# A written-out first projection, two beats fewer from scores to experts, and fewer turns of a shared PSUM bank

## What was changed

Batch 0's key, query and value projections leave the beat loop and become `project_first`, with loads of their own, DMAs of the query parts from ScalarE's queue, and a rest that VectorE takes straight from PSUM. Batch 1 and later keep the loop, at earlier beats. From scores to experts the stages lie closer: scores at beat 3 (4 before), hidden at 11 (13), out at 16 (18). The router's sum and the combination of the weights move from VectorE to GpSimd, the split of the maxima too; the copy of V moves to ScalarE and its bias is folded into the output bias by one matmul with `Wo`. `misc` is taken in eight places a batch: context and shift1 share one, weights and shift0 another, and V goes to the rotating banks. For the last gates, half of the rests of the activations go to VectorE. Clears of buffers and the splits of the weights are spread over other beats and engines.

```diff
-STATS, IN_T, PROJECT, STACK, LOAD_CTX = -6, -5, -3, -3, -5
-MAXIMA, SHIFTS, SCORES, VALUES, V_AT = 0, (2, 4), 4, 5, 2
-HEADS, CONTEXT, RESIDUAL, X2_T, ROUTER, RANKED, COMBINED = 8, 9, 9, 10, 11, 12, 12
-HIDDEN, DOWN, BIAS2, OUT = 13, 14, 15, 18
+STATS, NORM, IN_T, PROJECT, STACK, LOAD_CTX, ADD_BIAS = -10, -9, -8, -6, -5, -9, -6
+MAXIMA, SHIFTS, SCORES, VALUES = 0, (2, 4), 3, 4
+HEADS, CONTEXT, X2_T, ROUTER, COMBINED = 7, 8, 9, 9, 10
+HIDDEN, DOWN, BIAS2, OUT = 11, 12, 14, 16
-SPLITS, SPLIT_HI_FROM, SPLIT_LO_FROM = 4, 0, 3
-BIAS_SUM = 2
-BUSY_START, BUSY_BEAT = 16, 4
+SPLITS, SPLIT_HI_FROM, SPLIT_LO_FROM = 4, 4, 5
+BIAS_SUM, FOLD_BIAS = range(1, 5), 5
+BUSY_IDENT, BUSY_LOADS, BUSY_NORM, BUSY_BEATS = 4, 2, 2, (6, 3)
...
+            def combine_weights(b):
...
+                pool.wait_ge(pexp_ready, NT * b.n + NT)
+                pool.tensor_tensor(rsum_e[:, :], psum_e[:, :], minus_one[:, :], ALU.pow).then_inc(rsum_ready, 1)
+                pool.wait_ge(chosen_ready, b.n + 1)
+                for k in range(2):
+                    last = pool.tensor_tensor(pick[:, k, :, :], chosen[:, k, :, :], pexp[:, :, :], ALU.mult)
...
+            def project_first():
+                pe.wait_ge(c0_loaded, 16)
+                for t in range(NT):
+                    last = transpose(misc[:, t * P:(t + 1) * P], c_cur[:, 0, t, :])
+                last.then_inc(c0T_ps, 1)
...
+                pe.matmul(s_bank[0][:, 0, :], wk_grouped[:, :], inT[:, 0, 1, :], start=True, stop=True)\
+                  .then_inc(k0_ps, 1)
+                keep_busy(o_bank[:, 0, 0:P], BUSY_NORM)
+                pe.wait_ge(xn_ready, NT)
...
+                pe.matmul(s_bank[1][:, 0, :], wq_grouped[:, :], inT[:, 0, 0, :], start=True, stop=True)\
+                  .then_inc(q0_ps, 1)
+                value_projection(Batch(0))
...
+                uses = [(name, of) for name, of in (("ctxT", at(t, CONTEXT)), ("shift1", at(t, SHIFTS[1])),
+                                                    ("cwT", at(t, COMBINED)), ("shift0", at(t, SHIFTS[0]))) if of]
+                if uses:
+                    take_bank(*uses)
...
+                b = at(t, X2_T)
+                if b:
+                    x2_transposes(b)
                 if m or s:
-                    scores(QUAD * q + 2, m, s)
...
+                    scores(1, m, mq, s, sq)
+                b = at(t, CONTEXT)
+                if b:
+                    output_projection(b)
+                b = at(t, ROUTER)
+                if b:
+                    router(b)
```

More of the change, by code:

```diff
@@ L19 @@
 QK_BUFS = 4
-STACK_DMAS = 7
+V_BUFS = 3
+STACK_DMAS = 6
 EPS = 1e-5
@@ L60, in at, with after_first @@
     return Batch(n) if over == 0 and 0 <= n < B else None
+def after_first(t, beat):
+    b = at(t, beat)
+    return b if b and b.n else None
 def during(t, beat):
@@ L70, in stack_dmas, with low_on_vector, lows_done @@
 def stack_dmas(b):
-    return STACK_DMAS * (b.n // QK_BUFS + 1)
+    return STACK_DMAS * (b.n // QK_BUFS + 1) + b.n // QK_BUFS
+def low_on_vector(b, n):
+    return BEATS * b.n + HIDDEN + n // QUAD > LAST_MAXIMA and n % 2 == 1
+def lows_done(b, n, on_vector):
+    return sum(low_on_vector(Batch(k // TILES), k % TILES) == on_vector for k in range(TILES * b.n + n + 1))
 def group_of(b, half):
@@ L112, in turn_order @@
             order += [("hidden", TILES * h.n + QUAD * q + k) for k in range(QUAD)]
+        b = after_first(t, PROJECT)
+        if b:
+            order.append(("v", b.n))
     return order
@@ L251, in xattn_moe @@
         setup_bias2 = sem("setup_bias2")
-        wqk_grouped = sem("wqk_grouped")
+        wk_ready = sem("wk_ready")
+        wq_ready = sem("wq_ready")
         bqk_ps = sem("bqk_ps")
         bqk_ready = sem("bqk_ready")
+        bv_cols_ready = sem("bv_cols_ready")
+        fold_ps = sem("fold_ps")
+        bo_ready = sem("bo_ready")
+        c0T_ps = sem("c0T_ps")
+        c0T_ready = sem("c0T_ready")
+        k0_ps = sem("k0_ps")
+        x0T_ps = sem("x0T_ps")
+        q0_ps = sem("q0_ps")
+        q0_hi_ready = sem("q0_hi_ready")
+        k0_hi_ready = sem("k0_hi_ready")
         stat_ready = [sem("ln1_stat_ready"), sem("ln2_stat_ready")]
@@ L356, in stack @@
                     sp.wait_ge(k_rows_ready, b.n + 1)
[L357 to L366, removed]
+                sp.wait_ge(qk_hi_ready, 2 * b.n)
+                stack_whole(Qs, q_hi, (0, 1), b.buf, b.par)
+                stack_whole(Ks, k_hi, (0, 2), b.buf, b.par)
+                sp.wait_ge(qk_lo_ready, 2 * b.n)
+                stack_whole(Qs, q_lo, (2,), b.buf, b.par)
+                stack_whole(Ks, k_lo, (1,), b.buf, b.par)
             def shift(b, half):
@@ L375, in _ @@
             for t in beats:
+                b = at(t, OUT)
+                if b:
+                    sp.wait_ge(out_ready, b.n + 2)
+                    sp.dma_start(out[:, b.rows(), :], x_all[:, b.rows(), :]).then_inc(stored, 16)
+                b = at(t, LOAD_CTX)
+                if b and b.n >= 2:
+                    sp.wait_ge(inT_ps, b.n - 1)
+                    sp.dma_start(c_cur[:, b.par, :, :], ctx_in[:, b.rows(), :]).then_inc(c_loaded, 16)
+                b = after_first(t, STACK)
+                if b:
+                    stack(b)
+                    if b.n == 1:
+                        sp.dma_start(x_all[:, 3 * NT:, :], x[:, 3 * NT:, :]).then_inc(x_loaded, 16)
+                        sp.dma_start(w1_in, W1).then_inc(w1_loaded, 16)
                 for half in range(2):
@@ L379, in _ @@
                         shift(b, half)
[L380 to L390, removed]
             sp.wait_ge(stored, 16 * B)
@@ L402, in _, with key_rows @@
             pool.memset(minus_one[:, :], -1.0)
[L403 to L406, removed]
+            pool.memset(eps[:, :], EPS).then_inc(const_ready, 1)
             def query_rows(n):
                 pool.memset(Qs[n][:, :, :].bitcast(F32), 0.0).then_inc(q_rows_ready, 1)
+            def key_rows(n):
+                pool.memset(Ks[n][:, :, :].bitcast(F32), 1.0).then_inc(k_rows_ready, 1)
             def inverse_root(b, ln):
@@ L440, in weights_low, with split_maxima, stepped, add_bias @@
                     .then_inc(w_lo_ready, 1)
+            def split_maxima(b, half):
+                g = group_of(b, half)
+                whole = negm[:, b.par, :, HG * g:HG * (g + 1)].rearrange("p t (b q) -> p t b q", b=2)
+                hi, lo = (negm_parts[:, half, :, :, part, :] for part in range(2))
+                pool.wait_ge(negm_ready, H * b.n + HG * (half + 1))
+                pool.tensor_copy(hi, whole).then_inc(parts_hi[half], 1)
+                pool.wait_ge(parts_hi[half], b.n + 1)
+                pool.tensor_tensor(lo, whole, hi.bitcast(F32), ALU.subtract).then_inc(parts_ready[half], 1)
+            def combine_weights(b):
+                def stepped(steps):
+                    pool.wait_ge(pick_step, PICK_STEPS * b.n + steps)
+                pool.wait_ge(pexp_ready, NT * b.n + NT)
[3 more added lines that the diff above has]
+                    last = pool.tensor_tensor(pick[:, k, :, :], chosen[:, k, :, :], pexp[:, :, :], ALU.mult)
+                last.then_inc(pick_step, 1)
+                stepped(1)
+                pool.tensor_tensor(picked[:, :, :], pick[:, 0, :, :], pick[:, 1, :, :], ALU.add).then_inc(pick_step, 1)
+                stepped(2)
+                pool.wait_ge(rsum_ready, b.n + 1)
+                pool.tensor_tensor(cw[:, :, :], picked[:, :, :],
+                                   rsum_e[:, :].rearrange("p (t o) -> p t o", o=1).broadcast_to([P, NT, E]),
+                                   ALU.mult).then_inc(cw_ready, 1)
+            def add_bias(b):
+                if b.n == 0:
+                    pool.wait_ge(bo_ready, 1)
+                pool.wait_ge(xn_ready, NT * b.n + NT)
+                xb = x_all[:, b.rows(), :]
+                pool.tensor_tensor(xb, xb, bo_b[:, :, :].broadcast_to([P, NT, D]), ALU.add).then_inc(xbo_ready, 1)
             def second_part(b, n):
@@ L465, in _ @@
                                        ALU.subtract).then_inc(x2T_ready, 1)
-                b = at(t, PROJECT)
+                m, q = during(t, MAXIMA)
+                if m and q % 2 == 1:
+                    split_maxima(m, q // 2)
+                b = at(t, ROUTER)
                 if b:
-                    pool.wait_ge(qk_hi_ready, 2 * b.n + 2)
+                    combine_weights(b)
+                b = after_first(t, STACK)
+                if b:
+                    pool.wait_ge(qk_hi_ready, 2 * b.n)
                     for whole, hi, lo in ((q_whole, q_hi, q_lo), (k_whole, k_hi, k_lo)):
@@ L471, in _ @@
                                            ALU.subtract).then_inc(qk_lo_ready, 1)
[L472 to L480, removed]
+                b = at(t, ADD_BIAS)
+                if t == FOLD_BIAS:
+                    for n in range(FIRST_ADDED):
+                        add_bias(Batch(n))
+                if b and b.n >= FIRST_ADDED:
+                    add_bias(b)
```

(176 more changed lines are left out.)

400 lines of the change are left out of this document (191 added, 209 removed).

## The computation

```python
x = x + mha(layernorm(x), ctx, ctx)          # Q from x, K and V from ctx; softmax(QK/sqrt(8)) V Wo + bo
n = layernorm(x)
p = softmax(n @ Wr + br)                     # 8 experts
cw = p where p is among the two largest, else 0
x = x + sum_e cw[e] * (relu(n @ W1[e] + b1[e]) @ W2[e] + b2[e])
```

## Baseline

| what | value |
|---|---|
| profiled execution, time | 293.73 us |
| its span | 291.6 us |
| TensorE (PE) matmul busy | 245.1 us, 84% |
| VectorE (DVE) busy | 202.0 us, 69% |
| ScalarE (ACT) busy | 174.0 us, 60% |
| GpSimd (POOL) busy | 148.4 us, 51% |
| granted TensorE clock, mean | 0.964 |

### One profiled run, no edit

The page is one execution under the profiler, slowest core; times in us unless marked ns, Lnnn a source line. Parts: engine busy times, 40 slices in busy tenths (PEclk is TensorE's granted clock), DMA queues, the critical chain, the costliest instruction groups (busy, mean ns, idle before and its releaser), DMA issues.

```text
span 291.6 us, 6253 instructions
## 1 busy us (share of the span) xinstructions
PE 245.1 (84%) x2306; PEld 194.6 (67%) x2306; DVE 202.0 (69%) x541; ACT 174.0 (60%) x410; POOL 148.4 (51%) x265
## 2 busy tenths in 40 slices
PE   7917888989779889998999899979989996777495
PEld 7915665556546767876787677767767885666494
DVE  3803567777769797889788978888783656555352
ACT  2302327877669677867777777667757773253342
POOL 6090250733603863674386448545633575575373
PEclk9975599999999999999999999999999999999899
DMA  5860031302215203410430044003003201400400
GB/s 147 291 231 2 18 110 24 114 19 57 93 24 192 81 1 112 166 41 3 161 132 21 3 164 132 0 7 146 21 2 62 106 0 24 142 0 17 148 0 20
DMA packets 14558, 22.12 MB, mean 76 GB/s; under 512 B 2424, under 2 KB 11840, under 8 KB 14272
## 3 DMA queue, kind: packets, MB, share of 16 engines
q1 hardware_dynamic: 12096, 13.27, 14.2%
q10 hardware_dynamic: 2432, 8.46, 8.8%
HBM read 13.00 MB, written 1.11 MB: 48 GB/s over the span
## 4 chain that ended last, share of the span: by engine, by line
PE 45%; DVE 18%; issue 16%; POOL 12%; ACT 4%; DMA 3%; ACTq 1%; POOLq 0%; DVEq 0%
PE turn_bank L907 11%; PE y_bank L917 9%; DVE g_t L645 5%; PE o_bank L936 4%; PE s_bank L957 4%; DVE negm L627 4%; POOL g_lo L445 4%; POOL w_lo L439 3%; PE misc L791 3%; PE o_bank L892 3%; DMA cw_b<-cw_scratch 3%; PE y_bank L892 2%; PE misc L842 2%; DVE chosen L679 2%; PE turn_bank L963 2%
## 5 line engine op out<-in xcount | busy, mean ns | idle before, releaser
L445 POOL TENSOR_TENSOR g_lo<-g_t,g_hi 128x256 fp32r<-128x256 f32 x128 | 90.1, 734 | 66.0 <-ACT g_hi L501 66.0
L627 DVE TENSOR_REDUCE negm<-turn_bank 128x2 f32<-128x512 f32 x128 | 82.2, 685 | 29.6 <-PE turn_bank L963 28.7
L521 ACT ACTIVATE probs<-s_bank 128x512 f32<-128x512 f32 x128 | 69.3, 595 | 20.2 <-PE s_bank L957 19.5
L645 DVE SCALAR_TENSOR_TENSOR g_t<-turn_bank,b_neg,cw_b 128x256 f32<-128x256 f32 x128 | 58.6, 481 | 29.0 <-PE turn_bank L907 18.8
L501 ACT ACTIVATE g_hi<-g_t 128x256 fp32r<-128x256 f32 x128 | 49.9, 413 | 26.7 <-DVE g_t L645 25.9
L907 PE MATMUL turn_bank<-x2T_hi,w_hi 128*128 128x256 f32 x128 | 40.9, 320 | 3.7 <-DVE g_t L645 3.6
L470 POOL TENSOR_TENSOR q_lo<-q_whole,q_hi 128x256 fp32r<-128x256 f32 x8 | 5.9, 732 | 65.2 <-ACT k_hi L563 65.2
L957 PE MATMUL s_bank<-Qs,Ks 32*128 32x256 f32 x256 | 33.4, 328 | 5.3 <-ACT probs L521 3.9
L963 PE MATMUL turn_bank<-Ks,Qs 32*128 32x256 f32 x256 | 34.6, 341 | 3.1 <-DVE negm L627 3.1
L917 PE MATMUL y_bank<-g_hi,w_lo 128*128 128x256 f32 x128 | 36.6, 286 | 0.5 <-issue 0.4
L907 PE MATMUL turn_bank<-x2T_lo,w_hi 128*128 128x256 f32 x128 | 36.1, 282 | 0.0
(11 more groups left out here) (111 smaller groups left out, 393.6 us busy)
## 6 DMA issues: line engine op xcount, KB each, us to landing
cw_b<-cw_scratch ACTq DMA_DIRECT2D x8, 768.0 KB, 5.4
cw_b<-in_L_ffn_W_dram SPq DMA_DIRECT2D x2, 1024.0 KB, 7.8
Qs<-q_hi SPq DMA_DIRECT2D x16, 128.0 KB, 2.1
Ks<-k_hi SPq DMA_DIRECT2D x16, 128.0 KB, 2.4
cw_b<-cw_scratch ACTq DMA_DIRECT2D x8, 256.0 KB, 3.9
c_cur<-in_ctx_dram SPq DMA_DIRECT2D x8, 128.0 KB, 2.4
Qs<-zero_rows SPq DMA_DIRECT2D x8, 128.0 KB, 2.5
Qs<-q_lo SPq DMA_DIRECT2D x8, 128.0 KB, 2.1
```

The source lines that it names most:

```text
L445: pool.tensor_tensor(g_lo[:, n % G_BUFS, :], g_t[:, n % G_BUFS, :], g_hi[:, n % G_BUFS, :].bitcast(F32), ALU.subtract).then_inc(g_lo_ready, 1)
L521: act.activation(probs[:, h % P_BUFS, :, :], s_bank[h % 2][:, :, :], ACT.Exp, scale=EXP_SCALE).then_inc(p_ready, 1)
L627: dve.tensor_reduce(negm[:, b.par, :, maxima_head(b, h)], scores_bank(b, h), AX.X, ALU.max, negate=True).then_inc(negm_ready, 1)
L645: dve.scalar_tensor_tensor(g_t[:, n % G_BUFS, :], hidden_bank(b, n), b1_neg[:, n:n + 1], cw_b[:, b.par, n // 2, :], op0=ALU.max, op1=ALU.m ...
```

## Forecast, written ahead of the run

It took a chain of waits to bound the start, TensorE and VectorE the middle. 294.8 less 9.5 (start), 4 (full beats) and 6 (fewer beats) gave about 275.5 us; tighter round trips give back 1.5: 277 us, range 267 to 287.

## Timing with the edit

Slower: a run takes 1.1% more time than it did.

The changed kernel took 297.98 us (median of 15 runs, 295.85 to 300.68) against 293.75 us (15 runs): a ratio of 1.0111 with a 95% interval of 1.0076 to 1.0146. It is slower by about one per cent, where 277 us were forecast. The profiled execution took 300.68 us, above that median; two more profiled executions took 297.73 and 300.82 us, and one more of the kernel before 294.49 us.

The account below looks back on a forecast made before the run.

Parts of the forecast that it names:

- That price for a light beat: Start and end: four light beats of about 5 us become two full ones of 6.9 us, a gain of 6 us.
- First maxima at 14 to 15 us: Start: first reduction of maxima at 14 to 15 us instead of 24.25 us, a gain of 9.5 us.
- GpSimd's late layer norm: Start: TensorE stands 7.48 us until 23.17 us because GpSimd reaches the second batch's layer norm only at 20.75 us.
- A third of TensorE's idle time back, 0.2 us on each full beat: Middle: a third of TensorE's 8% idle time returns, 0.2 us on each of 21 full beats, 4 us.
- VectorE, which the forecast took to bind as well: Middle: TensorE busy 18.37 of 20 us and VectorE 18.19, so both bind; work leaves VectorE for GpSimd and ScalarE.
- The two more full beats: Expert work starts two beats earlier, so two full beats of 6.9 us replace four light ones of about 5 us.
- the wait of about 4 us for the broadcast weights: End: the 3.95 us wait for the broadcast weights stays.
- The rival named: Full beats: tighter round trips make TensorE wait 1 us more in each of 21, start gains half; about 304 us; slower: 0.04.

## Afterwards

### Why the prediction was wrong

**Main cause.** Light beats (those before the first expert work and those after the last maxima) were taken to cost 5 us each, so that four fewer would give 20 us, against two more full beats, which have attention and expert work, at 6.9 us each. The full ones cost what was forecast, 13.7 us; the light ones gave back 6.9 us; with 1.1 us from the start that leaves the profiled executions 5.7 us longer. That price for a light beat is the step that failed. What a light beat holds, matmuls and waits, moved into fewer beats: TensorE's idle time in the light beats was 25.9 us before and 27.0 us after (two executions, 65.9 and 71.5 us of stretch less 55.04 and 56.45 us busy, against 63.8 and 68.3 less 51.41 and 53.72).

Before the first expert work a beat grew from 5.05 to 5.83 us in the mean, so two fewer of them gave 1.5 us. With the weight splits and the order of the DMA queue put back as they were, the stretch took 59.1 us in place of 63.8. The end gave 5.4 us, and not through its beats: with two beats put back between router and experts and nothing else, the end took 66.3 us, as long as without them (66.8 us in the mean), and the kernel 298.93 us (median of four runs, one of them 290.26) against 297.98. The mean clock was then 0.93 in the light beats and 0.92 in the end, where the changed kernel had 0.89 and 0.84. That closer round trips are what lowers the clock fits these figures, but is argued and not shown.

**The clock.** The forecast left out that TensorE runs at 1.2 GHz in some stretches and at 2.4 in the others (a mean clock of 1.00 is 2.4 throughout). Before, the low clock stood mostly between 18 and 35 us, over waits, filler (matmuls that only keep TensorE busy) and the first maxima, and the end ran at a mean of 0.94 to 0.97; in three executions of the changed kernel the end ran at 0.83 to 0.88. The three experiments that kept this shorter end without filler in it lie there too, at 0.83, 0.87 and 0.89. The length of the end followed: 64.9 us at 0.88, 67.3 and 68.3 us at 0.83 and 0.84. A clock of 0.88 over 64.9 us is 15.6 us at half speed (64.9 x 0.12 x 2), 0.84 over 68.3 us is 21.9, so 6.3 us more at half speed cost 3.4 us, or 0.54 for each; from the other execution 0.33. A line through all six such ends gives 0.36, and TensorE's idle time is 13.8 to 14.6 us in each, so it is the clock and not the waits that sets them apart. At these rates the 13.6 us more than before cost, as an estimate, 5 to 6 us, which covers the 4.6 us by which the end fell short of the forecast. Before the first expert work the clock explains less: some 5 us more at half speed, or 2 us of the 8.5 us that are missing there.

The Trainium skill, page "TensorE: Matmul & The Clock Gate", Part 1, says that the array's clock is gated to half according to how busy the engine has recently been. The trace of the changed kernel agrees: after 6.87 us of matmuls in 10.40 us, with a wait of 2.18 us for a DMA at their end, the next 10.90 us ran at a mean of 0.53, and with that wait taken away this low stretch was absent. But the wait alone does not decide it: in the run without the filler ahead of the first maxima, the same 6.87 us in 10.40 us and a wait of 2.19 us were followed by 10.90 us at 1.00. What tipped it is open.

**"First maxima at 14 to 15 us".** The forecast had GpSimd's late layer norm as the wait to remove, worth 9.5 us. The first reduction of maxima came at 23.2 us, 1.1 us earlier than before in the mean. The step read the wait away but not what was put in its place: six beats run ahead of the first maxima, each with twelve passes of filler, which held 9.03 us of the chain. Without that filler the first reduction came at 18.3 us, still 3 us later than forecast, and the kernel took 297.00 us (median of five runs) with a ratio of 1.0123 to the kernel before, against 1.0111 with it. Whether the filler holds the clock is open: the start ran at 1.00 with it and 0.73 without, but in a second run without it at 1.00, with the first reduction at 19.3 us.

**"A third of TensorE's idle time back, 0.2 us on each full beat".** The idle time did fall, from 0.58 to 0.43 us a beat (129.20 less 118.11 us over 19 beats, 143.60 less 134.51 over 21). Its busy time rose by 0.19 us a beat, so a full beat took 6.84 us against 6.80 us before. VectorE, which the forecast took to bind as well, fell from 110.38 of 129.20 us busy to 106.91 of 143.60, and the beat got no shorter. Of the 0.19 us, 0.12 us comes from two passes in four beats of 0.74 us in place of 0.51: with scores three beats behind the maxima instead of four, both use the same rows of TensorE's array there, two groups of 32. A pass is eight matmuls of scores and maxima; forcing all eight passes in four beats of the kernel before into that state cost 2.7%. The other 0.07 us is not traced. The same page of the Trainium skill, section "Why this matters for your kernels", says that matmuls of few rows run together when each has a row group of its own, and the four equal starts agree.

**What was right.** The two more full beats (13.7 us against 13.8), the wait of about 4 us for the broadcast weights that stays (3.70 us), and that GpSimd's late norm no longer holds the start. The rival named, 1 us more in each full beat from tighter round trips, did not come.

**What adds up.** With the weight splits and the order of the DMA queue put back and the filler ahead of the first maxima left out, all in one run, the ratio to the kernel before was 1.0004, so by the ratio they hold the 3 us by which the kernel got slower than before; by the medians (296.07 against 294.00 us) they hold about half of the 4.2 us. By the stretches, the sum of the forecast, a gain of 19.5 us, lacks 8 us of lead, 13 us of light beats and 4 us of full beats, and that turns it into the loss of 5.7 us in the profiled executions. How the light beats' share splits between clock and waits was worked out for the end only, as an estimate.

### What to carry to other kernels

Price a pipeline by the work and the waits in its beats, never by their number: dropping light beats pays only if what stood in them overlaps with something else. Before shortening a chain, look at the granted clock by stretch; where TensorE is already waiting, closer round trips may be paid for in clock, as in the end of this kernel, and filler meant to hold the clock is itself on the chain if the first real matmul stands behind it. When stages of two batches share one engine pass, check their row groups again after every shift of a beat.

### What the runs showed of the hardware

Small changes of the waits moved the low clock by whole stretches, and not always the same way: one 2.18 us wait in the light beats went with 10.9 us at a mean of 0.53, and with it removed the clock was 1.00 in the next 8.0 us; yet without the filler at the start the same wait, after the same 6.87 us of matmuls in 10.40 us, was followed by 10.9 us at 1.00. The low stretch lay earlier then: from 9.0 to 29.6 us the mean was 0.52. Executions of one program differed by 3.1 us (295.9 and 299.0 us of span) with a full-beat stretch of 143.5 to 143.6 us in each, so that nearly all of the spread lay in the stretches with low clock.
